# Last group's gelu in four parts, first moments from PSUM, taps copied by ScalarE, and groups 4 to 7 in an order of their own

### Which function is being tuned?

```python
y = swapaxes(x, 1, 2)
for _ in range(2):
    y = _afb1d_low(y, h0)                 # 8 taps, stride 2
h = swapaxes(y, 1, 2)                     # (32, 99, 256)
q, k, v = split(_layernorm(h) @ W_qkv.T)
h = h + softmax(q * scale @ k.T) @ v
u = float2fix(_layernorm(h) @ w1 + b1, 8)
u = where(u > 4, u, where(u < -4, 0, interp(u, linspace(-4, 4, 33), gelu_at_those)))
h = h + float2fix(float2fix(u, 8) @ w2 + b2, 8)
```

### Which lines change?

The gelu of group 7 goes in four parts of two chunks (`LAST_PARTS`). The moments of group 0 are taken from PSUM, and ScalarE copies the low pass result out after the statistics. Both copies of the taps are done by ScalarE. The loop runs for groups 1 to 3 and not 1 to 5; the `closing` of each engine lists groups 4 to 7 step by step, each in an order of its own. The order inside `opening` and `iteration` changes too. The arithmetic is the same; the filler matmuls of the opening are 29 where they were 28, now 22 of them and not 16 ahead of the product that makes the low pass matrix. The diff, without the steps of groups 4 and 5 and a part of the order of ScalarE, VectorE and GpSimd:

```diff
-LAST_PARTS = 2
+LAST_PARTS = 4
 
...
-            for k in range(1, NG - 2):
+            for k in range(1, NG - 4):
                 iteration(Group(k))
             closing()
...
             act.dma_start(b1_row[:, :], b1.rearrange("(a f) -> a f", a=1)).then_inc(small_in, 16)
             act.wait_ge(h0_in, 16)
-            copy(own_taps[0:SIDE, :], taps[0:SIDE, 0:OWN]).then_inc(first_own, 1)
+            for side in range(2):
+                copy(own_taps[side * SIDE:(side + 1) * SIDE, :], taps[side * SIDE:(side + 1) * SIDE, side * OWN:(side + 1) * OWN]
+                     ).then_inc(own_made, 1)
...
@@ -542,6 +548,7 @@
 
             def half_y(i):
                 act.wait_ge(conv_half[i], 1)
+                act.wait_ge(bn_half[0][i], 1)
                 copy(y[:, 0, batches(i), :], psA[:, batches(i), :]).then_inc(y_half[i], 1)
 
...
@@ -614,47 +621,47 @@
                 half_y(0)
                 copy_qk()
                 copy_b1()
-                half_y(1)
                 half_x1(0)
                 copy_wv()
+                half_y(1)
                 half_t(0)
                 w1_part(0)
                 half_x1(1)
-                w1_part(1)
                 half_softmax(0)
                 half_t(1)
+                half_p(0)
                 half_v(0)
-                half_p(0)
                 half_softmax(1)
+                square_w1()
                 copy_y(g1, tokens_H)
                 half_v(1)
+                w1_part(1)
+                w2_part(0)
                 half_p(1)
-                square_w1()
+                w2_part(1)
                 normalize(g1)
                 half_x2(0)
                 x1_high(g1)
+                x1_whole(g1)
                 half_x2(1)
-                x1_whole(g1)
...
 # ScalarE, closing, its last part
+                round_out(g5, 0)
+                gelu_here(g6, 1)
                 split_x2(g7)
-                gelu_here(g6, 1)
                 gelu_next(g6, 1)
+                round_out(g5, 1)
                 quantize(g7, 0)
                 quantize(g7, 1)
                 unquantize(g6, 0)
                 quantize(g7, 2)
                 quantize(g7, 3)
-                quantize(g7, 4)
                 gelu_here(g7, 0)
                 gelu_next(g7, 0)
+                quantize(g7, 4)
+                unquantize(g6, 1)
                 quantize(g7, 5)
-                quantize(g7, 6)
-                unquantize(g6, 1)
-                quantize(g7, 7)
-                round_out(g5, 1)
                 gelu_here(g7, 1)
                 gelu_next(g7, 1)
+                gelu_here(g7, 2)
+                quantize(g7, 6)
+                gelu_next(g7, 2)
+                quantize(g7, 7)
+                round_out(g6, 0)
+                gelu_here(g7, 3)
+                round_out(g6, 1)
+                gelu_next(g7, 3)
                 unquantize(g7, 0)
-                round_out(g6, 0)
-                round_out(g6, 1)
                 unquantize(g7, 1)
+                unquantize(g7, 2)
+                unquantize(g7, 3)
                 store_last_blocks(g7)
...
@@ -748,12 +807,10 @@
                                     number_of.unsqueeze(2).broadcast_to(by_column),
                                     ALU.is_equal).then_inc(band_steps, 1)
             dve.wait_ge(h0_in, 16)
-            nc.vector.tensor_copy(own_taps[SIDE:P, :], taps[SIDE:P, OWN:TAPS]).then_inc(second_own, 1)
             dve.wait_ge(band_steps, 4)
             nc.vector.tensor_tensor(second_placed, second_placed, taps[:, :].unsqueeze(2).broadcast_to(by_lane),
                                     ALU.mult).then_inc(band_steps, 1)
-            dve.wait_ge(first_own, 1)
-            dve.wait_ge(second_own, 1)
+            dve.wait_ge(own_made, 2)
             nc.vector.tensor_tensor(first_placed, first_placed, own_taps.unsqueeze(2).broadcast_to(by_column),
                                     ALU.mult).then_inc(band_steps, 1)
             dve.wait_ge(band_steps, 5)
...
@@ -800,6 +857,8 @@
                 last.then_inc(moments_half[n][i], 1)
 
             def half_normalize(n, i, src):
+                if n == 0:
+                    dve.wait_ge(y_half[i], 1)
                 dve.wait_ge(rstd_half[n][i], 1)
                 for b in range(i * HB, (i + 1) * HB):
...
@@ -1008,33 +1067,33 @@
 
             def opening():
                 g0, g1, g2 = Group(0), Group(1), Group(2)
+                half_moments(0, 0, psA, conv_half[0])
+                half_normalize(0, 0, y_first)
+                half_moments(0, 1, psA, conv_half[1])
+                half_normalize(0, 1, y_first)
+                half_tops(0)
+                half_inverse_sums(0)
                 biases()
-                half_moments(0, 0, y_first, y_half[0])
-                half_normalize(0, 0, y_first)
-                half_moments(0, 1, y_first, y_half[1])
-                half_normalize(0, 1, y_first)
-                w1_part(0)
-                half_tops(0)
-                w1_part(1)
+                half_tops(1)
+                half_residual(0)
+                half_moments(1, 0, h1_first, h1_half[0])
+                half_inverse_sums(1)
                 qk_low()
-                half_tops(1)
-                half_inverse_sums(0)
-                half_residual(0)
-                half_inverse_sums(1)
-                half_moments(1, 0, h1_first, h1_half[0])
+                wv_low()
                 moments_of(g1, 0, y[:, g1.par, :, :], y_ready)
                 half_normalize(1, 0, h1_first)
+                size_up()
+                large_dve[0] = activation_size()
                 half_residual(1)
                 half_moments(1, 1, h1_first, h1_half[1])
-                size_up()
-                large_dve[0] = activation_size()
+                w1_part(0)
                 half_normalize(1, 1, h1_first)
                 half_x2(0)
+                split_x1(g1)
                 half_x2(1)
-                split_x1(g1)
+                w1_part(1)
                 moments_of(g2, 0, y[:, g2.par, :, :], y_ready)
                 w2_part(0)
-                wv_low()
                 row_tops(g1)
...
 # VectorE, closing, its last part
                 segments(g7, 0)
+                lines(g6, 1)
                 rests(g7, 0)
-                lines(g6, 1)
+                remainders(g6, 1)
+                segments(g7, 1)
                 slopes(g7, 0)
-                remainders(g6, 1)
+                rests(g7, 1)
                 rises(g7, 0)
-                segments(g7, 1)
-                rests(g7, 1)
+                segments(g7, 2)
+                finish(g5)
+                slopes(g7, 1)
+                rests(g7, 2)
+                rises(g7, 1)
+                segments(g7, 3)
+                slopes(g7, 2)
                 lines(g7, 0)
+                rests(g7, 3)
+                lines(g7, 1)
+                rises(g7, 2)
+                slopes(g7, 3)
+                lines(g7, 2)
+                rises(g7, 3)
+                lines(g7, 3)
+                finish(g6)
                 remainders(g7, 0)
-                slopes(g7, 1)
-                rises(g7, 1)
-                lines(g7, 1)
                 remainders(g7, 1)
-                finish(g5)
-                finish(g6)
+                remainders(g7, 2)
+                remainders(g7, 3)
                 round_out(g7, 0)
                 round_out(g7, 1)
                 finish_columns(g7, 0)
...
@@ -1365,18 +1482,20 @@
             def opening():
                 g0, g1, g2 = Group(0), Group(1), Group(2)
                 pe.wait_ge(ones_made, 1)
-                keep_busy(psC[:, 0, 0:COLS], 16)
+                keep_busy(psC[:, 0, 0:COLS], 2)
+                keep_busy(psC[:, 0, 0:COLS], 17)
+                keep_busy(psA[:, 0:2, :].rearrange("p b d -> p (b d)")[:, 0:COLS], 3)
                 lowpass_matrix()
+                pe.wait_ge(lowpass_made, 1)
+                keep_busy(psC[:, 0, 0:COLS], 2)
+                half_low_pass(0)
                 transposed_b1()
-                keep_busy(psA[:, 0:2, :].rearrange("p b d -> p (b d)")[:, 0:COLS], 3)
-                half_low_pass(0)
                 keep_busy(psH[:, 1, 0:COLS], 2)
                 keep_busy(psB[:, 0, 0:COLS], 3)
                 product_qk()
                 half_low_pass(1)
                 half_transposes(0, 0, psB)
                 transposed_wv()
-                pe.wait_ge(lowpass_made, 1)
                 half_queries(0)
                 pe.wait_ge(x1_half[0], 1)
                 half_values(0)
                 pe.wait_ge(b1_made, 2)
                 half_queries(1)
                 pe.wait_ge(t_half[0], 1)
-                keep_busy(psC[:, 0, 0:COLS], 2)
                 half_transpose_p(0)
                 pe.wait_ge(qk_whole, 1)
                 half_scores(1)
@@ -1398,41 +1516,40 @@
                 second_low_pass(1)
                 pe.wait_ge(x1_half[1], 1)
                 half_values(1)
+                pe.wait_ge(v_half[0], 1)
```

(242 more changed lines are left out.)

93 lines of the change are left out of this document (50 added, 43 removed).

### What does the profiler show before the change?

How to read it: one execution, slowest core, us unless ns; L and a number is a source line. 1 busy time by engine, 2 the same in 40 slices (tenths; PEclk the granted TensorE clock), 3 DMA queues, 4 the chain that set the end, 5 groups by cost and what they waited for, 6 DMA issues and landing times.

```text
span 265.0 us, 4292 instructions
## 1 busy us (share of the span) xinstructions
PE 245.6 (93%) x1534; PEld 221.4 (84%) x1534; DVE 219.3 (83%) x369; ACT 206.4 (78%) x301; POOL 37.2 (14%) x68
## 2 busy tenths in 40 slices
PE   6999689979999999999999999999999999989770
PEld 6585359878999979997999799988999899979760
DVE  7456857389998979898899979897989989999960
ACT  2265864899989788978898889879897998888710
POOL 4121404030032002300050003200320002000000
PEclk9999999999999999999999999999999999999996
DMA  6998919000720236002900290020001000000033
GB/s 165 320 310 219 278 20 281 0 0 2 216 71 2 62 87 203 1 25 71 255 2 1 64 273 14 2 61 2 0 2 57 6 0 2 0 0 2 0 97 87
DMA packets 21530, 21.63 MB, mean 82 GB/s; under 512 B 1038, under 2 KB 21252, under 8 KB 21509
## 3 DMA queue, kind: packets, MB, share of 16 engines
q1 hardware_dynamic: 20848, 20.94, 28.0%
q10 hardware_dynamic: 661, 0.41, 0.7%
HBM read 18.10 MB, written 3.24 MB: 81 GB/s over the span
## 4 chain that ended last, share of the span: by engine, by line
PE 64%; ACT 12%; DVE 10%; issue 6%; DMA 4%; POOL 1%; SPq 1%; DVEq 0%; ACTq 0%; POOLq 0%
PE psH L1178 18%; PE psB L1264 12%; PE psB L1178 6%; PE psC L1178 5%; PE psA L1199 4%; PE psC L1232 4%; PE psA L1246 3%; DMA xs<-in_x 3%; ACT g L522 3%; ACT gl_h L415 2%; PE psC L1208 2%; ACT g L515 2%; PE psB L1208 2%; DVE g L954 1%; DVE xn L899 1%
## 5 line engine op out<-in xcount | busy, mean ns | idle before, releaser
L1178 PE MATMUL psH<-x_h,w_h 128*128 128x400 f32 x128 | 46.9, 366 | 0.7 <-ACT kq L507 0.7
L1264 PE MATMUL psB<-gl_h,w_h 128*128 128x400 f32 x128 | 45.4, 355 | 1.6 <-ACT rounded_t L541 1.5
L1264 PE MATMUL psB<-gl_h,w_l 128*128 128x400 f32 x128 | 44.1, 345 | 0.0
L1178 PE MATMUL psH<-x_h,w_l 128*128 128x400 f32 x128 | 44.0, 344 | 0.0
L1178 PE MATMUL psH<-x_l,w_h 128*128 128x400 f32 x128 | 44.0, 344 | 0.0
L507 ACT ACTIVATE kq<-psH,b_q 128x400 int32<-128x400 f32 x64 | 36.8, 589 | 7.6 <-PE psH L1178 7.3
L368 POOL TENSOR_TENSOR vareps<-moments,eps 128x4 f32<-128x4 f32 x14 | 11.6, 831 | 161.2 <-DVE moments L892 161.2
L954 DVE TENSOR_TENSOR g<-g 128x1600 f32<-128x1600 f32 x16 | 29.2, 1823 | 3.7 <-ACT g L522 3.7
L1178 PEld LDWEIGHTS psH<-x_h,w_h 128*128 128x128 f32 x128 | 24.1, 188 | 6.8 <-issue 5.0
L968 DVE SCALAR_TENSOR_TENSOR seg<-g 128x1600 int32<-128x1600 f32 x16 | 29.2, 1824 | 0.4
L961 DVE SCALAR_TENSOR_TENSOR g<-kq,g 128x1600 f32<-128x1600 int32 x16 | 29.1, 1821 | 0.4
(11 more groups left out here) (159 smaller groups left out, 510.4 us busy)
## 6 DMA issues: line engine op xcount, KB each, us to landing
xs<-in_x SPq DMA_DIRECT2D x14, 512.0 KB, 6.1
xs<-in_x SPq DMA_DIRECT2D x7, 448.0 KB, 4.1
xs<-in_x SPq DMA_DIRECT2D x7, 384.0 KB, 7.2
g<-in_L_ffn_w SPq DMA_DIRECT2D x2, 1024.0 KB, 8.8
out<-h SPq DMA_DIRECT2D x20, 100.0 KB
xs<-in_x SPq DMA_DIRECT2D x4, 256.0 KB, 4.5
out<-h SPq DMA_DIRECT2D x6, 96.0 KB
seg<-in_L_attn_W_qkv SPq DMA_DIRECT2D x1, 512.0 KB, 5.3
```

Source lines behind the costliest of these rows:

```text
L1178: last = nc.tensor.matmul(dst, lhs(a, c), rhs(b, c), start=(n == 0), stop=(n == len(terms) - 1))
L1264: return nc.tensor.matmul(dst, w[:, c, d * P:(d + 1) * P], gl_h[:, c, :], start=((c, w) == (0, w2_h)), stop=((c, w) == (FC - 1, w2_l)))
```

### What were the times without the change?

| | us |
|---|---|
| median of 3 runs (lowest, highest) | 265.89 (265.45, 266.42) |
| the profiled execution | 266.8 |
| its span | 265.0 |
| PE, DVE, ACT, POOL busy | 245.6, 219.3, 206.4, 37.2 |
| chain of waits: PE, ACT, DVE, issue, DMA | 64%, 12%, 10%, 6%, 4% |

### Did it help?

The edit cost 1.0% of the run time.

| | before | after |
|---|---|---|
| median of 4 runs (lowest, highest), us | 266.02 (265.45, 266.42) | 269.17 (268.52, 269.93) |
| ratio, 95% interval | 1 | 1.0105 (1.0071 to 1.0140) |
| the profiled execution, its span, us | 266.8, 265.0 | 268.5, 266.4 |
| mean granted clock in it | 0.991 | 0.982 |

The change makes the kernel slower by 3.15 us by the medians, and by 1.05% or 2.8 us by the ratio. The profiled execution of after is the fastest of its four runs; the spans of two others were 267.7 and 267.8 us, at mean clocks of 0.970 and 0.976. So the trace shows a part of the loss only, 1.4 us of span.

The account below looks back on a forecast made before the run. The prediction took TensorE to bound the middle and VectorE the end. From 265.9 us it took 1.2 (opening), 0.7 (tail) and 0.5 (reordering groups 4 to 7), giving 263.5 us, range 261.5 to 266.2.

Parts of the forecast that it names:

- the order of groups 4 to 7: Closing part of the kernel: reordering these groups may close part of 2.6 us of gaps, a gain of 0.5 us.
- The opening: Start of the kernel: earlier transposes and low pass, less costs for copies, norms and filler, counted as 1.2 us faster.
- the start of the half's transposes 1.5 us earlier: Opening: with column norms and bound ahead of the residual, transposes of the normalized half start 1.5 us earlier.
- 0.3 for the filler: Opening: more filler matmuls before the first low pass may give back 0.3 us of the gain.
- 0.9 for the norms: Opening: column norms placed ahead of attention cost about 0.9 us of the gain.
- moved the bound: Opening, VectorE: the bound's reduction, 1.10 us of the chain, is done ahead of the residual.
- Filling the wait with the low pass: Opening: the low pass goes into TensorE's 1.12 us wait, no longer behind the half's transposes, worth 1.85 us.
- The middle: From 60 to 180 us TensorE is always busy, so another order of groups 1 to 4 can hardly gain.
- chunks that wait for ScalarE to empty their two PSUM buffers: Way to a slower kernel: 0.7 us in each of seven groups, 4.9 us, about 268.4 us; chance of slower 0.15.
- The tail in quarters: Behind the last line: 2.4 us less, against 1.2 for group 5's finish and 0.5 for instructions; net 0.7 us faster.

### Why was the prediction wrong?

The forecast was 263.5 us, within 261.5 to 266.2; the kernel took 269.17.

**The main cause was a term that wasn't in the sum: the order of groups 4 to 7 makes group 7's residual wait for a store.** The prediction put the new order down as a gain of 0.5 us, by closing gaps of VectorE. That step failed: from the second transposes of group 1 (those of the rows normalized ahead of the feed-forward part) to those of group 7, the kernel takes 167.55 us where it took 164.89, 2.7 us more. The prediction looked at how full the engines were, and not at who else needs the buffers that a moved step releases. The new order finishes group 4 at 213.37 us and not at 200.56; its store leaves one of three `h1` buffers that late, and group 7's residual needs that buffer. Before, 14.0 us lay between the two, of which a store takes 4.9; the finish moved by 12.8. VectorE waited 2.34 us, TensorE 3.69 us behind it (1.31 of them stay with a fourth buffer), and then sixteen matmuls took 3.99 us at the lower clock instead of 2.90. With a fourth buffer and nothing else changed, the kernel after took 264.33 us instead of 269.17; its ratio to the kernel before went from 1.0105 to 0.9903. With the opening of the kernel before put back, the fourth buffer took it from 0.9981 to 0.9842. The same fourth buffer in the kernel before changed nothing that can be measured (ratio 0.9980, 0.9949 to 1.0012). So the cost, 1.4 to 2.0% of the time, lies in the wait that the order made, and the rest of the change gains about 1%.

Without the wait the new order gains nothing either: with the fourth buffer the same way from group 1 to group 7 takes 165.22 us in all three traces that have it, 0.3 more than before. GpSimd's root on the way to group 7's transposes takes 2.46 us there and 1.01 before, by a cause that wasn't tested.

The traced spans add up: the opening costs 2.0 us, the way from group 1 to group 7 costs 2.7, the tail up to the last finish gains 0.7 and what goes by behind it 2.5. That is 1.4 us, as the spans of 266.4 and 265.0 say. So the wait for the store isn't the only loss: the opening is the second, and the gains at the end hide a part of both.

Part of it stays open. The trace accounts for 3.4 of the 4.8 us (spans of 266.4 and 263.0). The rest can only come from executions that were not traced: the traced one of the kernel after is the fastest of its four (268.52 us), and the one with the fourth buffer lies above its median (264.94 against 264.33). Two of the four of the kernel after had a lower mean clock, 0.970 and 0.976, against 0.982.

**The opening: expected 1.2 us faster, measured about 2 us slower (1.6 and 3.3 by the two pairs of ratios).** Group 1's second transposes moved from 58.74 to 60.78 us. With the opening put back, the kernel took 266.73 us instead of 269.17; with it put back on top of the fourth buffer, 262.51 instead of 264.33. The step that failed is "the start of the half's transposes 1.5 us earlier", those of the second half of group 0: they came 3.63 us later. Four differences make that up, from the traces:

- The attention of the second half starts 3.14 us later: 1.2 by the filler, and the rest mostly by the column norms, which wait 0.73 and take 1.08 us ahead of it. The prediction had 0.3 for the filler and 0.9 for the norms.
- From its end to the residual 1.10 us go by and not 0.53, since VectorE loads the bound's result into a register first (its timeline has 1.02 us between the bound and the residual). The prediction moved the bound in its sum and left that load out.
- From the moments to the normalized rows 1.97 us go by and not 2.59. This is the 1.5 us that the prediction counted; it is worth 0.6, as GpSimd's root and another split of weights still lie there.
- Another 0.5 us go by until the transposes, behind a low pass at the lower clock (2.76 us, was 1.85). That low clock isn't the change's alone, as said below on the clock.

Filling the wait with the low pass worked in the trace: by group 1's second transposes 3.63 us of delay have become 2.04. No run took this step alone.

The extra filler was priced at 0.3 us. It set the matrix product back by 1.4 us in the traced execution (6.78 to 8.21) and the second low pass by 1.2 (23.62 to 24.86). Sixteen instead of 22 gave 267.76 us. In that trace an input that came late took back about half: the matrix product started 1.95 us earlier and the second low pass 0.98. And the 22 don't always cost: where the first 19 of them took 5.03 us and not 6.48, the second low pass started at 23.46, ahead of the 23.62 before. So a part of the 2.04 us is how long the filler took in this execution. Over all traces, group 1's second transposes start at 58.21 to 59.71 with the old opening (four), at 60.62 to 61.08 with the new (three), and at 58.90 with the new one and the copies moved behind.

**The middle: no change expected, none found.** The second transposes of groups 2, 3 and 4 start 28.25 and 28.24 us apart before (87.26, 115.51, 143.75) and 28.22 and 28.23 after (89.28, 117.50, 145.73). The way to a slower kernel that the prediction named, chunks that wait for ScalarE to empty their two PSUM buffers, doesn't occur there, and isn't what made the kernel slower. It gave about 268.4 us; that this lies near the measured 269.17 is luck.

**The tail in quarters: 0.7 us faster expected, right in direction and too small.** From group 7's second transposes to the end of the last finish it is 34.2 us before and 33.5 after. With the fourth buffer, where the clock stays full there, it is 32.3, so 1.9 us are gained. What the prediction left out is the end of the stores: behind the last finish 7.1 us go by before and 4.6 after. In the stretch behind 250 us, 1.23 MB are stored before and 0.81 MB after, since group 5 is now finished at 244.76 and not at 250.77. That this is the reason is argued from the traces; no run moved that finish alone.

**The clock.** In the kernel after it fell to its lower level (1.2 GHz) behind TensorE's idle 3.69 us near 228 (mean granted clock 0.68 from 228.0 to 231.5), and once near 33 us (0.70 from 33.3 to 36.8), behind a stretch from 30.0 to 33.3 in which TensorE was busy 2.27 of 3.3 us. The Trainium skill, in "TensorE: Matmul & The Clock Gate", section "What's actually happening", says that the clock follows how busy the engine has been recently. By that rule, the trace near 228 us agrees. The fall near 33 us isn't explained: the kernel before was busy for only 1.96 us of the same 3.3 and kept its full clock. It isn't tied to the change either: it shows in two of the four traces with the old opening (the kernel before with a fourth buffer, and the kernel after with its opening put back) and in three of the four with the new one.

**The store.** The record of an issue says nothing of the store's length: the last issue ahead of the wait takes 0.42 us on the queue's engine, and 3.72 us go by until the buffer is free. The Trainium skill, in "Perfetto Trace Analysis", section "DMA Instruction — HWDGE (DVE, Sync)", says the same, that the movement of the data is not in the issuing instruction's window, and the trace agrees.

### What carries over to other kernels?

When a step that frees a buffer is moved later, list everyone who reuses the buffer and subtract the times: here 9.1 us of slack lay behind a store of group 4, and a new order that looked free, judged by how full the engines were, took 12.8. Work moved ahead of a wait helps only if it doesn't delay the chain that ends in the same wait; look at what stands behind it there, register loads too. Where a wait is suspected, a further buffer is the cheapest test, and the same buffer in the old kernel is its control.

### What did the runs show that was not expected?

- A gap of TensorE of a few microseconds cost more than itself in the kernel after: behind 3.69 us of idle time, sixteen matmuls took 3.99 us instead of 2.90.
- The same filler at the start isn't the same time in every execution: 19 matmuls took 6.48, 6.34 and 5.03 us in three kernels that have them alike. So a filler that just fits in one execution can delay the next: the product behind it started at 8.21, 8.07 and 6.75 us.
- GpSimd's last power of the variance took 2.46 or 2.47 us in all six traces with the new closing, and 1.01 us in both with the old. In the longer ones the closing has five such calls in a row of code where it had one. The cause wasn't tested; it lies on the chain to group 7's second transposes.
